# One gathered tile per round fetched row by row through SyncE

## The edit

The tile 3 of unit 24 (`ROW_TILE`) leaves GpSimd's list (`by_pool` in place of `gathered`, and `b_value` counts accordingly). The 128 source numbers of this tile are laid out on the host as one more input, `rows`, 128 per round, with a row of zeros behind the last round. SyncE loads the numbers of a round into one partition of SBUF (`load_rows`): those of the first round before the units begin, those of the next one after the last use of the current ones, in unit 22. In units 7 to 22 SyncE, after the window load, loads eight numbers into registers and issues eight transfers, each of one 256-byte row of `b_table` into one partition of `b_ring`. Their completions go to four semaphores in turn. TensorE waits for all four ahead of the source term of unit 24. The slot of unit 24 was last read by the source term of unit 24 a round earlier, which is done before SyncE's unit 7 is released.

```diff
--- before.py
+++ after.py
@@ -40,6 +40,9 @@
 LIST_AT = (21, 8)
 LOAD = dict(vector=32, scalar=40)
 LISTED = 656
+ROW_TILE = (24, 3)
+ROWS_A_STEP = 8
+ROWS_FROM = 7
 WORDS = 4
 
 AT = dict(load=0, ready=2, count=3, mean=4, up=5, hidden=6, down=7, sum=8, norm1=9, affine=10, sum2=11, norm2=12,
@@ -145,7 +148,8 @@
         lists[who] = to_ab[0:1, :, :, :, :].rearrange("o s t q n -> o (s t q n)").bitcast(I32)[:, at:at + words]\
             .rearrange("o (k n) -> o k n", n=LOAD[who])
         at += words
-    assert at <= SR * 2 * 2 * GJ * H
+    row_list = to_ab[0:1, :, :, :, :].rearrange("o s t q n -> o (s t q n)").bitcast(I32)[:, at:at + P]
+    assert at + P <= SR * 2 * 2 * GJ * H
     pad = sb("pad", [W, H], F32)
     rows = e_ring[0:1, :, :].rearrange("p s c -> p (s c)")
     startf, ahead = rows[:, 0:UNITS], rows[:, UNITS:2 * UNITS]
@@ -228,6 +232,8 @@
     a_in = [sem(f"a_in{i}") for i in range(RING)]
     b_in = [sem(f"b_in{i}") for i in range(BRING)]
     list_in = [sem(f"column_list_in{i}") for i in range(2)]
+    row_list_in = sem("row_list_in")
+    row_in = [sem(f"rows{q}_in") for q in range(4)]
     lead_in = sem("first_columns_in")
     s_cols = sem("column_nodes_in")
     s_byte = sem("column_bytes")
@@ -592,10 +598,14 @@
 
         return [k for k in range(TILES) if not (i in SPECIAL and k == TILES - 1)]
 
+    def by_pool(i):
+
+        return [k for k in gathered(i) if (i, k) != ROW_TILE]
+
     def b_value(r, i):
 
-        each = [16 * len(gathered(j)) for j in range(ROUND) if b_slot(j) == b_slot(i)]
-        so_far = [16 * len(gathered(j)) for j in range(i + 1) if b_slot(j) == b_slot(i)]
+        each = [16 * len(by_pool(j)) for j in range(ROUND) if b_slot(j) == b_slot(i)]
+        so_far = [16 * len(by_pool(j)) for j in range(i + 1) if b_slot(j) == b_slot(i)]
         return sum(each) * r + sum(so_far)
 
     def cols_value(who, r, i):
@@ -734,8 +744,30 @@
         load_list(eng, 0, 0, LEADIN, lead_in)
         load_list(eng, LEADIN, LEADIN, HALF_AT, list_in[0])
 
+        load_rows(eng, 0)
+
+    def load_rows(eng, r):
+
+        eng.dma_start(row_list, a["rows"][ds(r * P, P)].unsqueeze(0)).then_inc(row_list_in, 16)
+
+    def fetch_rows(eng, r, i):
+
+        first = (i - ROWS_FROM) * ROWS_A_STEP
+        if first == 0:
+            wait_alone(eng, row_list_in, 16 * r + 16)
+        _, nodes = nc.values_load_multi_w_load_instructions(
+            row_list[:, first:first + ROWS_A_STEP], engines=[eng.engine], min_val=0, max_val=N - 1,
+            skip_runtime_bounds_check_because="an edge's source is a node")
+        unit, tile = ROW_TILE
+        for q, node in enumerate(nodes):
+            eng.dma_start(b_ring[first + q:first + q + 1, b_slot(unit), tile, :], b_table[ds(node, 1), :])\
+               .then_inc(row_in[q % len(row_in)], 16)
+        if first + ROWS_A_STEP == P:
+            load_rows(eng, r + 1)
+
     def sync_last(eng):
 
+        eng.wait_ge(row_list_in, 16 * ROUNDS + 16)
         eng.wait_ge(list_in[0], 32 * ROUNDS + 32)
 
     def vector_first(eng):
@@ -788,6 +820,8 @@
                 wait_alone(eng, col_ok["vector"], copied)
                 wait_alone(eng, col_ok["scalar"], copied)
                 load_list(eng, chunk + LEADIN, LEADIN + half * HALF_AT, n, list_in[half])
+            if 0 <= i - ROWS_FROM < P // ROWS_A_STEP:
+                fetch_rows(eng, r, i)
             step(k)
 
     def pool_gathers(eng, units):
@@ -796,7 +830,7 @@
             r, i = divmod(u, ROUND)
             if u >= BLAG:
                 wait_alone(eng, pre_mm, u - BLAG + 1)
-            for k in gathered(i):
+            for k in by_pool(i):
                 eng.indirect_dma_start(b_ring[:, b_slot(i), k, :], None, b_table,
                                        bass.IndirectOffsetOnAxis(ap=src[:, u * TILES + k:u * TILES + k + 1], axis=0))\
                    .then_inc(b_in[b_slot(i)], 16)
@@ -848,6 +882,9 @@
             if j in SPECIAL and i < ADD_LAG + 1:
                 for who in COLS:
                     wait_alone(eng, col_ok[who], cols_value(who, rr, j))
+            if j == ROW_TILE[0]:
+                for arrived in row_in:
+                    wait_alone(eng, arrived, (rr + 1) * (16 * P // len(row_in)))
             eng.wait_ge(b_in[b_slot(j)], b_value(rr, j))
             source_term(eng, i, j, b_slot(j)).then_inc(pre_mm, 1)
             step(i)
@@ -1052,7 +1089,7 @@
     def pool_general(eng):
         a_table_stored(eng)
         for u in range(EARLY):
-            eng.wait_ge(b_in[b_slot(u)], 16 * len(gathered(u)))
+            eng.wait_ge(b_in[b_slot(u)], 16 * len(by_pool(u)))
         with eng.Fori(0, UNITS) as u:
             wait_alone(eng, gen["in"], 64 * u + 64)
             for k in range(TILES):
@@ -1169,6 +1206,8 @@
     for k in ("src", "dst"):
         d[k] = g[k].reshape(-1, P).T
     d["dst_row"] = g["dst"].reshape(-1)
+    rows = g["src"].reshape(-1, ROUND, TILES, P)[:, ROW_TILE[0], ROW_TILE[1], :]
+    d["rows"] = np.concatenate([rows, np.zeros_like(rows[0:1])]).reshape(-1)
     special = g["src"].reshape(-1, ROUND, TILES, P)[:, SPECIAL, TILES - 1, :]
     chunks = special.shape[0] * ROUND
     for who, (first, last) in dict(vector=(0, COLS["vector"]), scalar=(COLS["vector"], P)).items():
```

## The computation

```python
h_nodes = _mlp2(x, node_W1, node_b1, node_W2, node_b2)
h_edges = _mlp2(edge_attr, edge_W1, edge_b1, edge_W2, edge_b2)
msg_in = concatenate([h_nodes[dst], h_nodes[src], h_edges])
msgs = _mlp2(msg_in, msg_W1, msg_b1, msg_W2, msg_b2)
agg = segment_sum(msgs, dst) / maximum(counts, 1)
upd = _mlp2(concatenate([x, agg]), upd_W1, upd_b1, upd_W2, upd_b2)
out = layernorm(x + layernorm(x + upd) * ln_g + ln_b)
```

## Where the time went without the edit

| | us |
|---|---|
| median of three runs | 3641.66 |
| the profiled execution | 3643.69 |
| its span, first to last instruction | 3641.8 |
| GpSimd busy | 2698.5 (74%) |
| ScalarE busy | 2995.1 (82%) |
| TensorE busy | 2794.5 (77%) |
| VectorE busy | 2735.3 (75%) |

### One profiled run, no edit

How to read it: one execution, slowest core, us unless ns; L and a number is a source line. 1 busy time by engine, 2 the same in 40 slices (tenths; PEclk the granted TensorE clock), 3 DMA queues, 4 the chain that set the end, 5 groups by cost and what they waited for, 6 DMA issues and landing times.

```text
span 3641.8 us, 93892 instructions
## 1 busy us (share of the span) xinstructions
PE 2794.5 (77%) x16224; PEld 2174.9 (60%) x16224; DVE 2735.3 (75%) x20847; ACT 2995.1 (82%) x23073; POOL 2698.5 (74%) x2848
## 2 busy tenths in 40 slices
PE   4878778777877788787777778777777787887785
PEld 2666556555666566666655556565655565665564
DVE  4778778778678677777687787786787877777876
ACT  3998888888888888888888888888888888888885
POOL 4777777777777777777777777777777777777774
PEclk7777777778777777777687787777777777677776
DMA  7444444444444444444454444444444444444442
GB/s 218 95 100 98 86 91 95 94 101 95 92 98 87 92 100 91 98 101 87 88 103 86 100 95 94 97 89 89 101 91 98 101 88 93 88 94 100 95 94 44
DMA packets 257330, 350.11 MB, mean 96 GB/s; under 512 B 105688, under 2 KB 193069, under 8 KB 246862
## 3 DMA queue, kind: packets, MB, share of 16 engines
q1 hardware_dynamic: 163340, 245.92, 31.8%
q0 software_dynamic: 91424, 95.97, 14.3%
q10 hardware_dynamic: 1954, 2.14, 0.2%
HBM read 330.76 MB, written 13.01 MB: 94 GB/s over the span
## 4 chain that ended last, share of the span: by engine, by line
POOL 64%; issue 21%; PE 8%; DMA 4%; DVE 2%; ACT 0%; DVEq 0%; SPq 0%; POOLq 0%; ACTq 0%
POOL b_ring L800 64%; DMA b_ring<-b_table,src 4%; PE p_pre L686 2%; PE p_pre L692 2%; PE p_sum L706 1%; PE p_hid L815 1%; DVE colbuf L632 1%; DMA work<-in_xT 1%; PE p_pre L695 0%; DVE comb L902 0%; PE p_last L958 0%; PE p_hid L378 0%; PE p_last L959 0%; DMA b_table<-to_ab 0%; DVE stats L995 0%
## 5 line engine op out<-in xcount | busy, mean ns | idle before, releaser
L800 POOL DMA_INDIRECT b_ring<-b_table,src x2825 | 2676.1, 947 | 865.8 <-issue 850.2
L632 ACT COPY colbuf<-shared 64x4 uint8 x21134 | 2128.0, 190 | 152.1 <-issue 140.7
L632 DVE COPY colbuf<-shared 64x4 uint8 x17511 | 1375.4, 194 | 282.2 <-issue 275.6
L686 PE MATMUL p_pre<-wa_ring,comb 128*128 128x64 f32 x6250 | 1027.7, 325 | 0.0
L686 PEld LDWEIGHTS p_pre<-wa_ring,comb 128*128 128x128 f32 x6250 | 979.2, 241 | 1.0 <-issue 1.0
L692 PE MATMUL p_pre<-b_ring,ident 128*128 128x320 f32 (+1 forms) x1250 | 575.3, 552 | 490.8 <-DMA b_ring<-b_table,src 488.3
L717 ACT ACTIVATE comb<-p_hid,b_e 64x320 f32<-64x320 f32 x1250 | 652.8, 522 | 359.8 <-PE p_hid L815 346.4
L902 DVE SCALAR_TENSOR_TENSOR comb<-shared,p_const 64x640 f32<-64x640 int32 x625 | 554.1, 887 | 506.2 <-PE p_pre L686 420.8
L706 PEld LDWEIGHTS p_sum<-hot_ring,msg 128*65 128x65 f32 x6250 | 579.8, 178 | 476.5 <-DVE agg L912 280.7
L706 PE MATMUL p_sum<-hot_ring,msg 128*65 128x64 f32 x6250 | 641.3, 267 | 278.4 <-DVE agg L912 171.6
L692 PEld LDWEIGHTS p_pre<-b_ring,ident 128*128 128x128 f32 x1250 | 295.5, 250 | 691.1 <-DMA b_ring<-b_table,src 577.2
(11 more groups left out here) (106 smaller groups left out, 592.4 us busy)
## 6 DMA issues: line engine op xcount, KB each, us to landing
e_ring<-in_edgeT SPq DMA_DIRECT2D x250, 320.0 KB
shared<-in_dst_row SPq DMA_DIRECT2D x125, 640.0 KB
b_ring<-b_table,src POOLq DMA_INDIRECT x2825
e_ring<-in_edgeT SPq DMA_DIRECT2D x50, 400.0 KB
shared<-in_dst_row SPq DMA_DIRECT2D x25, 800.0 KB
wa_ring<-a_table SPq DMA_DIRECT2D x625, 16.0 KB
work<-in_xT SPq DMA_DIRECT2D x25, 250.0 KB
work<-in_x SPq DMA_DIRECT2D x25, 250.0 KB
```

What stands on the lines that cost most here:

```text
L632: end = copy(colbuf[:, special % COLBUF, at:at + 1].bitcast(U8), of[j])
L686: return eng.matmul(p_pre[:, i % 2, k * H:(k + 1) * H], comb[:, i % COMBS, k * P:(k + 1) * P], wa_ring[:, i % RING, :], start=k == 0, stop ...
L800: eng.indirect_dma_start(b_ring[:, b_slot(i), k, :], None, b_table, bass.IndirectOffsetOnAxis(ap=src[:, u * TILES + k:u * TILES + k + 1], ...
```

## A guess before measuring

GpSimd's gathers were taken to set the pace: 31.3 us removed, fetch counted at zero, so 3643.69 becomes 3612.4; with the median run 2.0 us lower, 3610.4, forecast as 3610.5 us, range 3606 to 3628.

## On the chip

Run time went down by 0.79%.

The changed kernel takes 3612.64 us (3610.95 to 3613.86, four runs), the kernel before 3641.15 in the same series: a ratio of 0.9921 with an interval of 0.9904 to 0.9938, 28.5 us less. The forecast was 3610.5, its range 3606 to 3628.

What follows compares the result with a forecast made beforehand.

Steps and rivals of the forecast that it cites:

- The removed gathers: GpSimd: one gather of 113 per round goes, 25 in all at 1.2519 us, 31.3 us, all on the path.
- The price of a row: SyncE: issuing one row transfer with its register work takes 0.44 us, between 0.27 and 0.68.
- the upper end: SyncE: 0.68 us per row, if a row costs as much as the 64-row window load with a register address.
- The register load: SyncE: loading eight row numbers into registers takes 0.6 us per fetch unit.
- The room on SyncE: SyncE: 1.36 us other work plus 4.1 us fetch, 5.5 us per unit, just inside GpSimd's 5.61.
- The cover: SyncE's queue: delays to chunks are swallowed by the eight-unit ring, thinnest at the start; whole fetch counted at zero.
- TensorE's wait for gathered rows: TensorE: its 488.3 us of waiting for gathered rows should fall by roughly 31 us.
- rival 1: SyncE: fetch units of 8.0 us make it the bound, 570 us more, some 4,180 us; chance 9%.
- 14 x + 7 + 44 = 141.5: Limit for SyncE's time x per unit: 6.46 us, or 0.56 us per row; below it GpSimd sets the round.
- The rule against small transfers: SyncE's row transfers: by the skill's overhead, paid in series, an estimated 16 us per unit where the prediction had 3.5.
- rival 4: SyncE: each row holds it until landed, 21 us per unit, 5,100 us more, 8,740 us; chance 1%.

Runs made afterwards that it cites:

- e1: The removal alone, against the kernel before: the gather of tile 3 of unit 24 dropped, no row fetch or waits in its place; 3608.24 us.
- e7: Changed kernel with sixteen rows in each of units 7 to 14 and none in 15 to 22; 3918.06 us.
- e6: Changed kernel with twelve row transfers per fetch unit, four of them repeats into a spare buffer nobody reads; 3815.02 us.
- e4: Changed kernel with the same 128 rows spread over units 5 to 22, four to nine per unit; 3618.04 us.
- e9: e4's spread over units 5 to 22, but every register load takes four or eight numbers from a multiple of four; 3611.72 us.

## Review

### Why the prediction was right

- **The removed gathers.** 25 x 1.2519 = 31.3 us: 3535.38 - 3504.10 = 31.3. Right, and e1 shows it without the rest: no fetch, the same pitch, and 33.0 us less.
- **The price of a row.** 0.44 was taken, 0.41 measured. The nearest row was the load of equal shape; 64 rows with a register address, the upper end, still cost 486 ns beside it.
- **The register load.** 0.6 was taken, 0.52 to 0.98 measured, the mean 0.84. With that the fetch comes to 0.84 + 8 x 0.41 = 4.1 us, the 4.1 that was foreseen: a row priced too high and a load priced too low cancel, which is luck.
- **The room on SyncE.** The waits for the second layer fell by 1603 us (2462 to 860), where 1640 was foreseen. All its waits fell from 2684 to 911 us, 4.4 us for each of 400 fetch units, gaps and the next round's list included. With the 1.36 us of other work a fetch unit is then an estimated 5.8 us against GpSimd's 5.61: just outside, where the prediction had 5.5, just inside. The nine units without rows make it up.
- **The cover.** "I count the whole fetch at zero" is the mis-sized term: the tail of this profile is 4.3 us longer, and e1, without the fetch, gains 4.5 us more than the changed kernel by the medians. SyncE is inside its unit only on average, and the ring that swallows its delays works as long as a next gather follows. After the last one nothing is left to swallow them, and TensorE's delay is the kernel's. In the first round, where the prediction saw the least cover, the source term of unit 24 began 16.6 us behind the unit's last gather, against 4.5 before, and the ring held: GpSimd did not wait. The cost shows in the last round instead.
- **A detail missed.** TensorE's wait for gathered rows fell by 147.5 us (488.3 to 340.8), not by 31. The fetch goes with it and not the removal, since e1 has 485.0. The waits for edge chunks took 28.5 us of it, and TensorE's busy time rose by 79.6 us (2794.5 to 2874.1) at a granted clock of 0.748 instead of 0.760; what part of that is the fetch's is not shown. At a pitch of 1.2519 us before and after, none of it cost time ahead of the last gather.
- **The limit of rival 1.** The prediction worked it out from 14 x + 7 + 44 = 141.5, the old round. With the new round of 140.2, which it uses in the same rival, x is 6.37 us and the limit 0.55 us per row. The measured 0.41 is under both.
- **The rule against small transfers.** The Trainium skill, "DMA: Bandwidth & Descriptors", Rules for kernel authors, says to coalesce many small transfers into a large one, since under 64 KB one pays mostly overhead. In this trace 256-byte transfers leave SyncE 0.41 us apart, and still do in e7 (sixteen in 6.39 us), so SyncE does not stand for the landing of each, as rival 4 had it. The small transfers have their price all the same: 16 x 4.4 = 70 us of SyncE per round for what cost GpSimd 1.25. The trade pays because SyncE had that time to spare; in e6 and e7, where the rows hold up the chunks, the price shows.

### What to carry to other kernels

When one engine sets the pace by a fixed price per instruction, an instruction taken off it is worth that price, even if a queue with time to spare needs 128 transfers for it, as long as the delays that this brings stay within what the buffers hold. Spare time on average is not enough: eight and ten rows per unit passed, twelve, or sixteen in half as many units, did not. Ask what the moved work stands in front of on its new queue, and look for its cost where the buffers between the engines have no next item to hide it: at the end. A price that the trace lacked was here best read from the nearest row of equal shape.

### What the runs showed of the hardware that was not expected

- A load of numbers from SBUF into SyncE's registers depends on their count and on where it starts in the list. From multiples of four, four numbers took 0.30 to 0.75 us, eight 0.52 to 0.98, nine 0.74 to 1.22 (e4), sixteen 0.97 to 1.43 (e7). From other starts four took 0.87 to 1.32 and nine 1.87 to 2.33 (e4).
- In e4 alone 1088 of 2800 gathers took 952 ns or more, and their pitch rose from 1.2519 to 1.2546 us, 7.6 us over the run, with GpSimd's program unchanged. In e9, without the long register loads, it was gone; the path is open.
